# Half-array matmuls first in every second linear unit, with a new merge of the instruction lanes

## The chip, the cores and the metric

The kernel runs on one core of a Trainium2 chip. The metric is the device time of one launch in microseconds (us). A core has five engines that run side by side, each through its own fixed list of instructions: TensorE (PE; matmuls, and its weight loads PEld), VectorE (DVE), ScalarE (ACT), GpSimd (POOL) and SyncE (SP, which only issues transfers here). They wait for each other through semaphores.

## The reference

Four sequences (`B = 4`) of `T = 750` tokens with 192 features go through three blocks; the last two have a residual.

```python
# mixer: 192 -> 384, convolution over 4 tokens, gate, back to 192, normalise
xe = einsum('bld,ed->ble', x, W_in)
h  = silu(conv(xe) + conv_b)
y  = einsum('blf,df->bld', silu(h @ W_x.T) * silu(h @ W_z.T), W_out)
h  = gamma * (y - mean) / (std + EPS) + beta
# causal attention, 12 heads of 16
h  = h + attention(layernorm(h), w_attn, b_attn, w_proj, b_proj)
# three experts of 64 features, each a causal attention, mixed with gate weights
h  = h + experts(layernorm(h), Wqk, Wv, conv_w, glob, Wg1, Wg2, Wp)
```

The convolution gives 749 tokens per sequence, and the kernel stores 749. Of interest here are the linears with 192 inputs: `W_in`, the attention's q, k (unit `qk`), v (`v`) and projection (`p`), the experts' q and k (`fq`), values and gate (`vg`), and `Wp` (`p2`).

## The kernel before

A sample is one sequence; its tokens are six tiles of 125. TensorE contracts over at most 128 rows, so 192 inputs are one **whole** contraction over 128 rows (`W[:, 0]`, plane 0 of the weights) and one **half** contraction over 64 (plane 1). The 64 remaining features are stored twice over: the first half of the tokens in partitions 0 to 63, the second half in 64 to 127 (the tiles `xT`, `nT`, `nT2`, `yT` have width `T + HALF`). So two half matmuls, one on rows 0 to 63 of the array and one on rows 64 to 127, work on different tokens and can run side by side.

A **unit** is what fills one or two of the six PSUM banks that serve as a ring. `features_of` makes a unit of 128 output features for all tokens (units `xe`, `qk`, `fq`, three of each per sample), `tokens_of` one of two token tiles (units `v`, `p`, `vg`, `p2`, three each). Both issue, in this order: two whole matmuls (start of accumulation), two half ones (end). That is 21 units per sample, 84 in the program. A float32 matmul goes through the array in two passes, so the profile shows two MATMUL and two LDWEIGHTS records per matmul. By `features_of` the whole ones stand under L702 and the half ones under L706, by `tokens_of` under L715 and L719.

Other units that matter here: `xt`, `nt` and `n2` are transposes (L668, L672, L673) ahead of a linear; `xg`, `zg` (L682) and `y` (L693) are the mixer's other products; `s1` are scores whose row maxima VectorE takes (L738, L740; experts L730, L732), `mt` their transpose (L838, L841), `s2` the scores again for the exponential (L758; experts L755, L756), `pv` the products with the values (L771), `yt` the transposed result (L779).

**What sets the order.** Every engine walks the same list `ORDER` and takes its own part of each step. `ORDER` is a merge of ten lanes, written out as letters with counts in a string: `m` and `n` are the mixer of samples 0, 2 and of 1, 3; `s`, `t`, `e` first scores, transposed maxima with their round trip through DRAM (`md`), second scores; `v` products; `f` the experts' preparation; `o` the output; `b`, `l` two single steps. The order within a lane is fixed; the string says how the lanes interleave. Ring banks are given out in the order of the units (`banks_in_turn`): a unit takes the banks that have been owned longest, and TensorE waits until their previous owner has been emptied by ScalarE or VectorE.

The steps that the prediction follows: `cv` (convolution taps, VectorE), `th`, `h` (its tanh and gate), `g` (POOL), `m0`, `n0`, `m1`, `n1` with `r0`, `r1` (normalisations on VectorE with POOL), whose result `hn` is what `nt` transposes; `sp` (VectorE splits q and k into three bfloat16 parts), `pw` (SP writes them to `stackd`, twelve transfers for `n` = 0 and 1), `ld` (SP reads the stacks back into `qs`, `ks`), then `s1`.

Of the kernel before, what the change touches and what calls it, by code (L numbers as in the profile page):

```python
# [227 lines left out]
v e s e v e t e t v e n v e n6 v e v e2 v e3 n e2 n2 v e2 v e2 n2 b n v2 e2 l n5 v n7 m n2 s13 v s m2 v t2 n m3
n2 m4 s3 m e3 s e2 n e s2 e v e n s e s e s2 v e2 m s v e s2 v e s m v2 t2 m n2 v m2 n2 m3 v2 e2 v f2 e v f e2
f2 v f5 e3 v e s2 m2 f m f m s e f m s3 f2 m s f b f5 m2 f m3 f2 s f5 s f2 m2 f2 m s2 f2 s3 v n v s2 e s5 m t s3  # L230
e s m4 t m3 e t2 m v s2 e v e m3 t s m v e2 v m e4 m3 e m4 v e2 s v e s m f t f e f2 m v2 f2 e2 m2 v m3 l v m e
m7 e m s v s v s4 v e2 m s2 v e v e s3 v2 e2 s t v s2 v e t s2 v e v e t2 v e s3 v e v s2 e m v2 e m s3 m v e m
v e s2 v e v e s e2 s v e s e2 v e2 v e2 s v e2 o t2 o v2 e2 o2 v2 e2 v o v2 e m s o s2 v2 f5 e2 m e v f2 e f3 e
m2 f2 s3 f s f5 s2 f v e2 f2 v e2 f2 s3 v s2 v f6 b n3 f e2 t n v2 n3 t f e2 n5 f e n v e f n4 e2 n3 e v e3 f n4
v e v e s2 f s2 n f6 e n3 s n2 s n s n v2 n e t2 s6 n s l t2 s4 n4 e n3 s t v n2 s e v n2 v s e n v e s2 n v e v
e s2 n3 v2 e2 v n s v e n v e n2 v e s2 n t v e s2 n s2 n2 t2 n3 v e v n3 e n v2 e v e v e v e n3 v e3 v n2 v e4
n v e2 o e n3 v e2 o v e v e n s3 o s2 o s2 n v2 s n s v s n s2 o s o v s2 n t s2 v s2 v t e s e v e2 v e s e s
e s e s4 v e s e v t e2 v e t v e v e v e2 v e5 v f4 e2 v f4 e2 v e v f2 e l f8 s4 f6 s4 f s6 f v t f8 v t e v f
s2 e2 s e s e f e2 f e v e2 s f v e2 s v e s t v f s e f s4 v2 t s2 v b e2 f v2 t s2 v f v f4 v f4 s v e v e s v
e f2 v e t v e f t v e f2 v2 e v t e v e v e v e v e f7 v2 e v e v e v e f3 v f9 s8 t s3 v s3 f2 v t3 e2 o s f v  # L240
e s v e s v e s v e f v e v e o t f4 t v2 e v e v e v e v e v o e v2 e v e v e v e v2 o v o8
# [1273 lines left out]
```

How the kernel before makes its waits and increments, by code:

```python
            def run():  # L574
                for b, key in ORDER:
                    st, what = key[:2]
                    r, u = SPACE[b], int(b == B - 1)
                    if key == ("M", "x"):
                        if b >= 2:
                            sp.wait_ge(*filled_at(HAD_SPACE[b], ("M", "xt", NK - 1)))
                        sp.dma_start(source[b][0:PW, :, :], tokens(x, b)[0:PW]).then_inc(x_in.of(b), 16)
                        if b:
                            sp.dma_start(source[b][PW:P, :, :], tokens(x, b)[PW:P]).then_inc(x_in.of(b), 16)
                    elif what == "pw":
                        n = key[2]
                        sp.wait_ge(*split.at(b, 4 * (n + 1)))
                        for p0, rows_, tile, to in SEGMENTS[n]:
                            for at, count, part, spread in QRUNS if tile < NK else KRUNS:
                                own = parts[r][p0:p0 + rows_, n % 2]
# [4 lines left out]
                    elif what == "ld":  # L596
                        g = key[2]
                        last = steps("A", "s2", {"M0": 0, "A2": 1, "M1": NG - 1}[f"{st}{g}"])[-1]
                        if st == "A":
                            sp.wait_ge(*filled_at(b, last))
                        elif b:
                            sp.wait_ge(*filled_at(b - 1, last))
# [10 lines left out]
                        g = key[2]
                        sp.wait_ge(*emptied_at(b, (st, "mt", g)))
                        if st != "F":
```

## Time and profile before

| | |
|---|---|
| median of three runs | 719.18 us (715.15 to 719.43) |
| profiled execution, its time | 716.11 us |
| its span | 712.9 us |
| TensorE busy | 654.7 us (92%) |
| VectorE, ScalarE, GpSimd busy | 489.9, 308.0, 180.8 us |
| mean granted TensorE clock | 0.964 |

The span is from the first to the last instruction; some 3 us of the time lie around it. A busy TensorE is not one at its peak: a matmul's record lasts longer than its turn in the array, so the distance from one start to the next is what a matmul costs. The granted clock is a share of 2.4 GHz; at 0.5 it is 1.2 GHz.

### The profile page before, as it was taken

How to read it: one execution, taken by the hardware profiler on the slowest of the kernel's cores; microseconds unless marked ns; L12 is line 12 of the kernel's file. 1: busy time of each engine (PE TensorE's matmuls, PEld its weight loads, DVE VectorE, ACT ScalarE, POOL GpSimd, SP SyncE). 2: the span in 40 equal slices, each digit the busy share in tenths (PEclk: the TensorE clock that was granted, in tenths of full speed). 3: DMA queues.
4: the chain of work that ended last, by engine and by line, in shares of the span. 5: the costliest groups of instructions: out<-in, count | busy, mean ns of one | idle time of the engine just before them, and what ended most of it. 6: DMA issues, size and time to landing. Idle time of an engine off the chain costs nothing.

```text
span 712.9 us, 11051 instructions
## 1 busy us (share of the span) xinstructions
PE 654.7 (92%) x4152; PEld 394.0 (55%) x4152; DVE 489.9 (69%) x1047; ACT 308.0 (43%) x443; POOL 180.8 (25%) x295
## 2 busy tenths in 40 slices
PE   7799797998999999999999999999999869997897
PEld 4357474443555556466564555765564434664675
DVE  2796559748889678888467875894684495833752
ACT  3332220472447443732746752235526745356242
POOL 3025121160015414512223122431202502431110
PEclk9999897899899999999999999999999989999799
DMA  7300084107233000280230000205710200000002
GB/s 217 81 0 1 10 203 113 34 3 194 69 86 77 1 0 4 57 198 10 67 98 2 2 1 0 68 1 132 195 35 3 65 2 2 2 3 0 2 2 65
DMA packets 30587, 37.52 MB, mean 53 GB/s; under 512 B 5223, under 2 KB 30003, under 8 KB 30408
## 3 DMA queue, kind: packets, MB, share of 16 engines
q1 hardware_dynamic: 29989, 36.46, 20.1%
q8 instruction: 33, 0.54, 0.3%
q10 hardware_dynamic: 547, 0.37, 0.2%
q14 instruction: 18, 0.15, 0.1%
HBM read 20.48 MB, written 16.34 MB: 52 GB/s over the span
## 4 chain that ended last, share of the span: by engine, by line
PE 63%; DVE 21%; ACT 7%; POOL 4%; issue 4%; DMA 1%; ACTq 0%; DVEq 0%; POOLq 0%
PE acc L771 13%; PE ps L682 10%; PE ps L758 5%; PE ps L702 5%; PE ps L738 5%; PE ps L715 4%; DVE m L1236 4%; PE ps L706 3%; PE ps L719 3%; DVE m L1232 3%; PE ps L730 2%; PE ps L755 2%; PE ps L779 2%; PE ps L756 2%; DVE cv L1155 2%
## 5 line engine op out<-in xcount | busy, mean ns | idle before, releaser
L1430 POOL TENSOR_SCALAR_AFFINE_SELECT pt<-pt 125x500 f32<-125x500 f32 (+1 forms) x144 | 75.6, 528 | 360.6 <-ACT pt L973 277.0
L973 ACT ACTIVATE pt<-ps 125x750 f32<-125x750 f32 (+4 forms) x168 | 105.0, 656 | 114.9 <-PE ps L756 67.8
L738 PE MATMUL ps<-ks,qs 96*128 96x500 bf16 (+3 forms) x384 | 90.0, 324 | 11.7 <-DVE m L1236 6.6
L682 PE MATMUL ps<-cv,W 128*128 128x375 f32 x288 | 94.5, 484 | 1.0 <-DVE gT L1167 0.7
L1232 DVE TENSOR_REDUCE m<-ps 125x1 f32<-125x625 f32 (+1 forms) x96 | 79.2, 865 | 16.6 <-PE ps L740 15.7
L758 PE MATMUL ps<-qs,ks 98*128 98x250 bf16 (+3 forms) x384 | 76.2, 308 | 6.8 <-DVE m L1236 2.1
L1236 DVE TENSOR_REDUCE m<-ps 125x4 f32<-125x500 f32 (+2 forms) x72 | 70.4, 1019 | 13.7 <-PE ps L740 13.6
L682 PEld LDWEIGHTS ps<-cv,W 128*128 128x128 f32 x288 | 54.0, 191 | 38.0 <-issue 2.6
L977 ACT ACTIVATE pt<-ps 125x1000 f32<-125x1000 f32 (+1 forms) x72 | 59.7, 864 | 31.0 <-PE ps L758 30.5
L771 PE MATMUL acc<-pt,vaug 125*32 125x250 f32 (+3 forms) x960 | 67.1, 394 | 3.2 <-POOL pt L1430 3.0
L771 PE MATMUL acc<-pt,v 125*65 125x250 f32 (+3 forms) x240 | 65.6, 388 | 2.9 <-POOL pt L1430 2.8
L740 PE MATMUL ps<-mask_q,idb 125*128 125x125 bf16 x288 | 59.7, 228 | 0.0
L738 PEld LDWEIGHTS ps<-ks,qs 96*128 96x128 bf16 x384 | 33.0, 102 | 43.3 <-DVE m L1236 10.7
L758 PEld LDWEIGHTS ps<-qs,ks 98*128 98x128 bf16 x384 | 28.7, 99 | 43.9 <-issue 12.5
L1228 DVE TENSOR_REDUCE mf<-ps 125x1 f32<-125x126 f32 (+2 forms) x72 | 41.3, 604 | 8.0 <-PE ps L732 7.3
L1395 POOL TENSOR_TENSOR gT<-gT,sg 128x750 f32<-128x750 f32 x12 | 21.1, 1761 | 100.4 <-DVE sg L1167 100.4
L947 ACT ACTIVATE tg<-ps 128x750 f32<-128x750 f32 x24 | 19.1, 796 | 61.6 <-PE ps L682 61.4
L771 PEld LDWEIGHTS acc<-pt,vaug 125*32 125x32 f32 x960 | 24.4, 109 | 34.5 <-issue 19.9
L755 PE MATMUL ps<-qa,ka 128*128 128x500 f32 (+2 forms) x96 | 40.9, 428 | 0.0
L1155 DVE SCALAR_TENSOR_TENSOR cv<-xe,Cc,cv 128x750 f32<-128x750 f32 x36 | 38.2, 1061 | 3.6 <-DVE cv L1150 0.5
L771 PEld LDWEIGHTS acc<-pt,v 125*65 125x65 f32 x240 | 28.9, 139 | 20.5 <-issue 11.6
L989 ACT ACTIVATE ysb<-acc 128x750 f32<-128x750 f32 (+1 forms) x24 | 19.0, 792 | 48.1 <-PE acc L771 47.8
(191 smaller groups left out, 1080.6 us busy)
## 6 DMA issues: line engine op xcount, KB each, us to landing
stackd<-parts SPq DMA_DIRECT2D x16, 281.2 KB, 3.7
qs<-stackd SPq DMA_DIRECT2D x8, 562.5 KB, 5.0
ks<-stackd SPq DMA_DIRECT2D x8, 562.5 KB, 6.4
stackd<-parts SPq DMA_DIRECT2D x8, 421.9 KB, 3.5
stackd<-parts SPq DMA_DIRECT2D x16, 140.6 KB, 3.5
qs<-stackd SPq DMA_DIRECT2D x8, 281.2 KB, 3.6
ks<-stackd SPq DMA_DIRECT2D x8, 281.2 KB, 4.9
xin<-x_dram SPq DMA_DIRECT2D x3, 504.0 KB
```

The source lines that it names most:

```text
L682: mm = nc.tensor.matmul(d[0:m, C1 + s:C1 + s + HALF], w[k], src[k][:, s:s + HALF], start=(k == 0), stop=(k == n - 1))
L738: nc.tensor.matmul(d[0:WL, c + s:c + e], qs[0:STACK, SLOT[g], h + k, P * i:P * i + WL], ks[0:STACK, SLOT[g], h + k, s:e], start=True, stop ...
L740: mm = nc.tensor.matmul(d[0:WL, c + P * i:c + z0], idb[0:P, 0:WL], mask_q[:, 0:P], start=False, stop=True)
L755: nc.tensor.matmul(dst, ka[:, g, P * i:P * i + WL], qa[:, g, s:e], start=True, stop=False)
L758: mm = nc.tensor.matmul(d[0:WL, c + s:c + e], ks[:, SLOT[g], h + k, P * i:P * i + WL], qs[:, SLOT[g], h + k, s:e], start=True, stop=True)
L771: mm = nc.tensor.matmul(acc[m0:m1, C0 + s:C0 + e], w, pt[:, i % 2, h, s:e], start=(i == 0), stop=(P * (i + 1) == e))
L973: ins = nc.scalar.activation(pt[:, i % 2, h, a0:T], ring(b, key)[0:P, c:c + T - a0], ACT.Exp, scale=HD ** -0.5 if st == "F" else DH ** -0.5)
L977: ins = nc.scalar.activation(pt[:, i % 2, h:h + heads, P * i:T], ring(b, key)[0:P, :].rearrange("p (h c) -> p h c", h=heads)[:, :, 0:T - P ...
L1155: nc.vector.scalar_tensor_tensor(cv[r][:, n, :], xe[r][:, n, k:k + T], Cc[:, w + k:w + k + 1], cv[r][:, n, :], ALU.mult, ALU.add).then_inc ...
L1232: ins = nc.vector.tensor_reduce(m3[:, n % 2, c:c + 1], ring(b, key)[0:P, C0:C0 + z0], AX.X, ALU.max)
L1236: ins = nc.vector.tensor_reduce(m3[:, n % 2, 0:HG * NT].rearrange("p (h t) -> p h t", t=NT)[:, h:h + heads, i], ring(b, key)[0:P, :].rearr ...
L1430: nc.gpsimd.affine_select(out=diag, in_=diag, compare_op=ALU.is_ge, fill=0.0, base=0, pattern=[[0, diag.shape[1]], [1, P]], channel_multip ...
```

## The change

A unit's key holds its number (`key[2]`: 0, 1 or 2). With an odd number, the unit now issues its two half matmuls first (they start the accumulation) and its two whole ones last (they end it). Units 0 and 2 are as before. The number of matmuls and their sizes are the same. The string of `ORDER` is new throughout.

```diff
 ORDER = merged("""
-m2 n m15 n m3 n m5 n8 m n m n9 m4 n4 m2 n m20 n m2 n2 m14 n4 m4 n m5 n10 m2 s14 t s6 t e3 s e s e s e s e2 s3 m
...
+m19 n5 m2 n m4 n6 m n6 m3 n6 m n m4 n m14 n2 m7 n2 m8 n m7 b m3 n m4 n m3 n9 s14 t s4 t e s e s e s e s e2 s e s
...
+            def halves(key, whole, half):
+
+                first = key[2] % 2
+                for n in range(2):
+                    (half if first else whole)(n, True)
+                for n in range(2):
+                    mm = (whole if first else half)(n, False)
+                return mm
+
             def features_of(b, key, o, src):
 
                 d = ring(b, key)
-                for n in range(2):
+
+                def whole(n, first):
                     c = C1 + HALF * n
-                    nc.tensor.matmul(d[:, c:c + HALF], W[:, 0, o:o + KA], src[:, HALF * n:HALF * (n + 1)],
-                                     start=True, stop=False)
-                for n in range(2):
+                    return nc.tensor.matmul(d[:, c:c + HALF], W[:, 0, o:o + KA], src[:, HALF * n:HALF * (n + 1)],
+                                            start=first, stop=not first)
+
+                def half(n, first):
                     c = C1 + HALF * n
-                    mm = nc.tensor.matmul(d[:, c:c + HALF], W[KB * n:KB * (n + 1), 1, o:o + KA],
-                                          src[KB * n:KB * (n + 1), T:T + HALF], start=False, stop=True)
-                return mm
+                    return nc.tensor.matmul(d[:, c:c + HALF], W[KB * n:KB * (n + 1), 1, o:o + KA],
+                                            src[KB * n:KB * (n + 1), T:T + HALF], start=first, stop=not first)
+                return halves(key, whole, half)
```

`tokens_of` is changed in the same way. Three places show what stands in a row; x2 is two matmuls.

TensorE, sample 0's `qk` and `v` (from `nT_0`), with sample 1's `xg`, `zg` (from `cv_1`) between. Before:

```order
39 L702 MATMUL ps<-nT_0,W 128x375 x2
40 L706 MATMUL ps<-nT_0,W 128x375 x2
41 L702 MATMUL ps<-nT_0,W 128x375 x2
42 L706 MATMUL ps<-nT_0,W 128x375 x2
43 L682 MATMUL ps<-cv_1,W3 128x375 x18
44 L702 MATMUL ps<-nT_0,W 128x375 x2
45 L706 MATMUL ps<-nT_0,W 128x375 x2
46 L715 MATMUL ps<-W,nT_0 125x192 x2
47 L719 MATMUL ps<-W,nT_0 125x192 x2
```

With the change (L712 and L727 are whole, L717 and L732 half):

```order
35 L712 MATMUL ps<-nT_0,W 128x375 x2
36 L717 MATMUL ps<-nT_0,W 128x375 x4
37 L712 MATMUL ps<-nT_0,W 128x375 x4
38 L717 MATMUL ps<-nT_0,W 128x375 x2
39 L682 MATMUL ps<-cv_1,W3 128x375 x12
40 L727 MATMUL ps<-W,nT_0 125x192 x2
41 L732 MATMUL ps<-W,nT_0 125x192 x4
42 L727 MATMUL ps<-W,nT_0 125x192 x4
43 L732 MATMUL ps<-W,nT_0 125x192 x2
```

Three `qk` units that alternated six times now have three alternations inside, and six of the eighteen L682 matmuls (one unit, sample 1's `zg` 1) have gone ahead of this place. TensorE just before it, between `y` of sample 0 and the transposes of `hn`; the piece of the difference:

```order
 L693 MATMUL ps<-W,gT 125x192 x18
-L682 MATMUL ps<-cv,W 128x375 x12
+L682 MATMUL ps<-cv,W 128x375 x18
 L668 MATMUL ps<-idf,hn 128x125 x6
 L672 MATMUL ps<-idf,hn 128x125
```

That unit now stands between `y` and the transposes. ScalarE, at the start of the program (L926 and L939 empty `xe`, L938 and L951 are the tanh of `cv`). Before:

```order
8 L926 ACTIVATE xe_0<-ps 128x750 x3
9 L938 ACTIVATE tg_0<-cv_0 128x750
10 L906 ACTIVATE xT_1<-ps 128x750
11 L906 ACTIVATE xT_1<-ps 128x375
12 L938 ACTIVATE tg_0<-cv_0 128x750 x2
13 L926 ACTIVATE xe_1<-ps 128x750 x3
```

With the change:

```order
9 L951 ACTIVATE tg_0<-cv_0 128x750
10 L919 ACTIVATE xT_1<-ps 128x750
11 L919 ACTIVATE xT_1<-ps 128x375
12 L939 ACTIVATE xe_1<-ps 128x750 x2
13 L951 ACTIVATE tg_0<-cv_0 128x750 x2
14 L939 ACTIVATE xe_1<-ps 128x750
```

Two of sample 1's three `xe` units are emptied ahead of sample 0's last two tanh instead of behind them.

## Rows read from the trace of the kernel before

**Rows 1.** The page: TensorE's busy tenths and granted clock in 40 slices of 17.8 us.

```profile
PE   7799797998999999999999999999999869997897
PEclk9999897899899999999999999999999989999799
```

**Rows 2.** TensorE in order of time: start us, us, line, tile, count [idle before <-releaser].

```profile
184.25 1.53 PE L702 MATMUL ps<-xT,W 128*128 128x375 f32 x4
...
186.54 1.53 PE L702 MATMUL ps<-xT,W 128*128 128x375 f32 x4
...
108.12 0.92 PE L715 MATMUL ps<-W,nT 128*125 128x192 f32 x4
...
109.50 0.23 PE L738 MATMUL ps<-ks,qs 96*128 96x125 bf16 x1
```

**Rows 3.** The same view, stretches without a change of array shape, and what follows.

```profile
85.72 11.61 PE L682 MATMUL ps<-cv,W 128*128 128x375 f32 x36
97.17 1.42 PE L702 MATMUL ps<-nT,W 128*128 128x375 f32 x4
...
100.93 6.09 PE L693 MATMUL ps<-W,gT 128*125 128x192 f32 x36
106.86 0.81 PE L715 MATMUL ps<-W,nT 128*125 128x192 f32 x4
```

**Rows 4.** Inside one unit: PE and PEld in windows of some ns around 185.3 to 186.2.

```profile
185.31 0.48 PE L702 MATMUL ps<-xT,W 128*128 128x375 f32 x1
185.71 0.30 PEld L706 LDWEIGHTS ps<-xT,W 64*128 64x128 f32 x4 [0.53 <-issue]
185.71 0.58 PE L706 MATMUL ps<-xT,W 64*128 64x375 f32 x2
186.13 0.48 PE L706 MATMUL ps<-xT,W 64*128 64x375 f32 x2
```

**Rows 5.** VectorE and TensorE around the first layer norm, 72 to 85 us.

```profile
72.54 0.91 DVE L1167 SCALAR_TENSOR_TENSOR sg<-tg,ps 128x750 f32<-128x750 f32 x1
76.23 1.48 PE L668 MATMUL ps<-idf,hn 125*128 125x125 f32 x6 [4.19 <-DVE hn L1068]
79.63 2.84 PE L702 MATMUL ps<-nT,W 128*128 128x375 f32 x4 [0.67 <-ACT nT L906]
83.43 1.53 PE L702 MATMUL ps<-nT,W 128*128 128x375 f32 x4
```

**Rows 6.** Busy time by stretch: us, PE, PEld, DVE, ACT, POOL, granted clock, DMA share, GB/s.

```profile
27.00:34.00 7.00, 7.00 (x18) 3.56 (x19) 4.09 (x9) 1.30 (x2) 0.00 (x0) 0.76 0.01 2
76.30:82.80 6.50, 5.83 (x18) 3.73 (x20) 0.63 (x1) 1.28 (x2) 0.00 (x0) 0.50 0.00 0
100.00:120.00 20.00, 17.61 (x112) 12.06 (x111) 18.53 (x41) 1.84 (x4) 5.45 (x11) 0.92 0.69 173
```

**Rows 7.** VectorE and TensorE at the start, 25 to 36 us.

```profile
25.19 1.92 DVE L1160 SCALAR_TENSOR_TENSOR cv<-tg,cv 128x750 f32<-128x750 f32 x2
26.87 1.57 PE L702 MATMUL ps<-xT,W 128*128 128x375 f32 x4 [3.14 <-ACT xe L926]
29.92 1.62 PE L682 MATMUL ps<-cv,W 128*128 128x375 f32 x2
...
35.75 0.94 DVE L1167 SCALAR_TENSOR_TENSOR gT<-tg,ps 128x750 f32<-128x750 f32 x1 [4.21 <-ACT tg L947]
```

**Rows 8.** SyncE's queue, 84 to 110 us, and a row of the page on these transfers' landing.

```profile
87.59 8.94 SPq L594 DMA_DIRECT2D stackd<-parts  x12
99.28 0.48 SPq L609 DMA_DIRECT2D ks<-stackd  x1
...
ks<-stackd SPq DMA_DIRECT2D x8, 562.5 KB, 6.4
```

**Rows 9.** TensorE in order of time, at waits of later stages.

```profile
568.88 0.21 PE L738 MATMUL ps<-ks,qs 96*128 96x125 bf16 x1 [0.54 <-DMA ks<-stackd]
...
661.02 0.44 PE L730 MATMUL ps<-ka,qa 128*128 128x126 f32 x1 [5.19 <-DVE kb L1328]
```

More of the change, by code:

```diff
@@ L226 @@
 ORDER = merged("""
-m2 n m15 n m3 n m5 n8 m n m n9 m4 n4 m2 n m20 n m2 n2 m14 n4 m4 n m5 n10 m2 s14 t s6 t e3 s e s e s e s e2 s3 m
[L228 to L241, printed above, removed]
+m19 n5 m2 n m4 n6 m n6 m3 n6 m n m4 n m14 n2 m7 n2 m8 n m7 b m3 n m4 n m3 n9 s14 t s4 t e s e s e s e s e2 s e s
@@ new lines @@
+e s3 v e s e v e t e v e v e v t e v n5 e n e v n4 e5 v e n3 e v e2 n2 m v2 e2 l n7 m n4 v2 m2 v m n2 s14 n t m2
+t n3 m n2 m s3 e s2 e s e s2 e s e s3 e m v e2 s e s e m v e t e m t m3 v e v e m3 v e2 n e v m n e n v e n e m3
+v2 e s2 v f2 e s2 v f3 v2 f e f2 e s v e2 f b m s m f3 m s2 m s f4 s f s m2 f2 s2 f5 m2 f m s f6 m2 f2 s5 f2 s2
+m2 f s t s3 f v s e m4 v e t m2 v m2 t e s4 v e2 m2 v e2 m3 e3 m3 v e2 m3 s v e m e v t2 f e t m2 f3 v e l m2 v2
+e m12 v e s v s4 m v e2 s2 v e v e s3 v2 e2 v t s2 v e s2 v e s m v e t v e t2 s2 v2 s e2 s3 v2 e s v e s2 v e
@@ L242 @@
+s f2 b e3 s3 v e s e v f t2 e2 v f e v e v e v e2 v f e5 v e f2 e v e2 v e v e f3 l f8 s2 f4 s5 f2 s7 f v2 t2 f8
+e3 v s2 e2 s e s2 e2 f2 v e s e v s f e2 s2 v t s e s f2 v t e s5 v2 t2 e f v s2 v2 t2 f e v2 f3 v2 f3 e v f e v
+e v e v e v e f5 v2 e v e v e f v e v e v e f6 v2 e v e v e v e f6 v f8 v s6 f2 t s5 t s4 f v e s e t s v e s f
+v e v e o v e f4 t v e v e o t v2 e v e v e t v e v e v o e v2 e v e v e v e v2 o v o8
 """)
@@ L708, in features_of, with whole @@
-                return mm
+                    return nc.tensor.matmul(d[:, c:c + HALF], W[KB * n:KB * (n + 1), 1, o:o + KA],
+                                            src[KB * n:KB * (n + 1), T:T + HALF], start=first, stop=not first)
+                return halves(key, whole, half)
             def tokens_of(b, key, src, o, width):
                 d = ring(b, key)
-                for n in range(2):
+                def whole(n, first):
                     i = key[2] + NT // 2 * n
-                    nc.tensor.matmul(d[0:P, 512 * n:512 * n + width], src[:, P * i:P * (i + 1)], W[:, 0, o:o + width],
-                                     start=True, stop=False)
@@ L717, in tokens_of, with half @@
-                for n in range(2):
+                    return nc.tensor.matmul(d[0:P, 512 * n:512 * n + width], src[:, P * i:P * (i + 1)],
+                                            W[:, 0, o:o + width], start=first, stop=not first)
+                def half(n, first):
                     c = T + P * key[2]
-                    mm = nc.tensor.matmul(d[0:P, 512 * n:512 * n + width], src[KB * n:KB * (n + 1), c:c + P],
-                                          W[KB * n:KB * (n + 1), 1, o:o + width], start=False, stop=True)
@@ L721, in tokens_of @@
-                return mm
+                    return nc.tensor.matmul(d[0:P, 512 * n:512 * n + width], src[KB * n:KB * (n + 1), c:c + P],
+                                            W[KB * n:KB * (n + 1), 1, o:o + width], start=first, stop=not first)
+                return halves(key, whole, half)
             def maxima_scores(key, d):
```

5 lines of the change are left out of this document (added).

## Prediction

> **What bounds the kernel now.** I read the page first. TensorE is busy 92% of the span, and its digits are 9 nearly throughout the middle, from about 200 to 560 us; the low digits stand at the start and in the last quarter, and the granted clock dips at the same places [rows 1]. So TensorE's own instructions set the time in the middle; at the ends it waits. Next I read TensorE in order of time. What a matmul costs there is the distance to the next start, so the price of a change of array shape is to be read from distances, not from busy time. The largest idle stretches of TensorE are 5.19 us before 661.02 [rows 9], 4.19 us before 76.23 [rows 5] and 3.14 us before 26.87 [rows 7]; between 180 and 560 us none reaches 0.7 us.
>
> **The price of a switch.** One `xe` unit begins at 184.25 and the next at 186.54: 2.29 us [rows 2]. In a run of equal whole matmuls 36 passes take 97.17 - 85.72 = 11.45 us, 0.318 us each [rows 3]. The unit has four whole passes and two pairs of half passes, each pair side by side: six turns, 6 x 0.318 = 1.91 us. The other 0.38 us are two changes, whole to half and half to whole, 0.19 us each. Where they sit: the last whole pass starts at 185.31 and the half ones at 185.71, 0.40 us later instead of 0.318; the second pair starts at 186.13, 0.42 us later [rows 4]. So a change makes the next weight load wait until the array has taken its last column (0.09), and then that load itself (0.10) is no longer hidden. The units by tokens agree: 109.50 - 108.12 = 1.38 us [rows 2] against six turns of 5.93/36 = 0.165 us [rows 3], 0.99 us; two changes cost 0.39 us.
>
> The Trainium skill, page "TensorEngine Tiling", section "Key Properties", says that changing the tiling mode drains TensorE, while going to another tile of the same mode does not; the trace agrees, with 0.19 us for each change. A rule of the same notes speaks against a part of the gain and is a rival below.
>
> **The change part by part.** *Fewer switches.* A half segment of one unit now touches that of the next where an even unit 0 and its unit 1 are neighbours on TensorE. I counted them in the new order: fifteen pairs (`xe` of samples 0 and 1, `qk` of 0 and 1, `v` of 0, `vg` of all four, `fq` of 1 and 2, `p` of 2 and 3, `p2` of 0 and 3). 84 half segments become 69; each one less saves two changes. 15 x 0.385 = 5.8 us of TensorE's work. A unit 1 that stands alone costs what it did: half-whole has as many changes as whole-half. What lies beside other work: the two `xe` pairs (the start runs at the pace of the convolution on VectorE), sample 3's `vg` pair (it stands before the 5.19 us hole, which ends with VectorE's `kb` [rows 9] and only grows), and half of sample 2's `fq` pair (its follower waits 0.54 us for a stack anyway [rows 9]). That leaves 11.5 x 0.385 = 4.4 us, 0.8 of it (`qk` and `v` of sample 0) within the next term, so **3.6 us** elsewhere. Changes of shape in the products over 32 columns (L771) are as many in both orders, so they give nothing.
>
> *The first 110 us.* (a) Sample 1's `xe` 2 starts at 26.87 because its banks are emptied behind sample 0's last two tanh [rows 7]; in the new order they are emptied ahead, and the unit can follow its forerunner. Then `xg` 0 can start when VectorE's `h` ends, 25.19 + 1.92 = 27.1, instead of 29.92: 2.8 us. VectorE sat idle for 4.21 us before 35.75, waiting for just this unit [rows 7], so it comes forward too, and its new order empties `xg` 1 three taps earlier, which keeps TensorE's ring from filling up. The granted clock was 0.76 from 27 to 34 [rows 6], so 7 x 0.24 x 2 = 3.4 us ran at 1.2 GHz and cost 1.7; with 1.5 us idle in place of 3.1 most of that should go too. I take 2.8 + 1.4 = 4.2 us; bounds 0 (VectorE's chain of taps catches up with it) and 4.5. (b) TensorE is idle for 4.19 us before the transposes of `hn` [rows 5]. The new order puts a `zg` unit there, 12 x 0.318 = 3.8 us of work that stood behind. Its banks were those of `y`, emptied long before, and `hn` isn't later, since the one instruction that moves ahead of its last steps, `sg` (0.91 us), stood among them already [rows 5]. (c) After the idle stretch the granted clock is 0.50, 1.2 GHz, from 76.3 to 82.8 [rows 6]. The transposes and the first `qk` ran in it: 83.43 - 79.63 = 3.80 us [rows 5] for a unit of 2.29, and 2.6 for twelve transpose records of 1.3. If TensorE is busy up to there the clock should hold: 2.8 us. (d) The two pairs, 0.8. Together 4.2 + 3.8 + 2.8 + 0.8 = 11.6 us by the first scores, which started at 109.50 [rows 2]. But these wait for stacks too: twelve writes are issued from 87.59 on for 8.94 us, the last read at 99.28 for 0.48, and such a read lands 6.4 us after its issue [rows 8], at 106.2. The chain to it begins with `qk` 0 and is earlier by (a) and (c), 7.0 us: 99.2. So **10.3 us**; bounds: 3.8 + 0.8 = 4.6 (the ring and the clock as before), and 11.6.
>
> *What the new order costs.* Between sample 0's first transposed maxima and the second scores that need their round trip stand 1.1 us fewer of TensorE's matmuls (the `s1` of row tile 3 come later), and one normalisation step of sample 1 (`m1`, about 0.9 us of VectorE) comes behind the first maxima, where VectorE is busy 18.53 of 20 us [rows 6]. I count both in full, **+1.9 us**; least 0. For the other stages I compared, in both orders, how much of TensorE's work stands between each step and the one that needs it (maxima to transposes, second scores to products, products to results, a bank's owner to the next): the distances are alike, so I count nothing, with 3 us to either side.
>
> **Sum**, against the profiled execution's own 716.11 us: 716.1 - 3.6 - 10.3 + 1.9 = 704.1 us. The median of the runs shown is 3.1 us above that execution and the lowest 1.0 below; I add 1 us for it and predict **705 us**.
>
> **The rivals.** *Only the switches pay.* The holes of the start come back elsewhere, since VectorE is busy 18.53 of 20 us from 100 to 120 [rows 6]: an earlier TensorE would only wait longer for maxima. Then 716.1 - 4.4 = 711.7 us. Against: that stretch starts with the first scores, so all of it moves.
>
> *The second half unit doesn't run on.* No row shows two half units in a row. If its weights had to wait for the matmul on the same rows, the wait and the load of a switch (0.19) would stay once per pair, and the pairs would give half: 705 + 2.2 = 707 us. The page "TensorE: Matmul & The Clock Gate" of the Trainium skill, section "The mechanism", says that a weight load overlaps with running matmuls only on other row groups. Against it: the four half loads lie within 185.71 and 186.01, so the loads of the second passes run while both halves of the first pass, 0.58 us long, still occupy all rows [rows 4]; the rule would have them wait until 186.13 or so.
>
> *Nothing of the start arrives*, and of the pairs only those in the busy middle: 716.1 - 2.6 = 713.5.
>
> *Slower.* The place is the layer norm of samples 1 to 3: VectorE's steps to `hn` now stand among maxima and emptying in another way. If `hn` comes over 3 us after TensorE is ready, the case of 76.23 repeats: 4.2 us idle and 2.8 us of low clock, 7 us each [rows 5, 6]. Three times is 21 us: 705 + 21 = 726; from the second on (719) it ends above the profiled time before. Against: in both orders about as much of TensorE's work stands between `y` and those transposes, and the clock digits between 200 and 560 us show no fall [rows 1].
>
> That the change doesn't do what it says is excluded by the order: half matmuls stand four in a row.
>
> **How the numbers follow.** The forecast has 0.50, from 700 to 711: the bounds of the start (+5.7, -1.3) and 3 us for the rest of the order, not both at their ends. Still better, below 700, 0.05. Only the switches 0.13; halves that don't run on 0.12; nothing of the start 0.14; slower 0.06. One per cent, about what a measurement of this kernel can tell from no change, is 7.2 us: below 712.0 counts as faster. The forecast, the better case, the halves and half of the first rival lie there: 0.50 + 0.05 + 0.12 + 0.07 = 0.74. Within 1%: 0.06 + 0.14 = 0.20. Slower: 0.06. The range leaves out the slower case and the tail below: 698 to 715.
>
> **What the profile would show.** L717 four in a row, with starts of one pair to the next 0.32 us apart across the units and 2.29 + 2.29 - 0.38 = 4.20 us for two units; `xg` 0 at about 27 us; no idle TensorE before the transposes of `hn` near 72 us and a granted clock of 1.00 behind it; the first scores at about 99 us, behind a short wait for `ks`; the rest shifted as a whole. The prediction is wrong if TensorE's idle time moves to the maxima between 100 and 200 us, or if the clock falls at other places.

## The result and the profile after

The median of 13 executions fell from 717.87 to 711.13 us; the ratio is **0.992, 95% interval 0.9898 to 0.9941**. Faster, by 0.8%, where the forecast of 705 us meant 1.5% against the profiled execution and 2% against the median shown. The time lies within the range given (698 to 715), but the gain is about half of what was forecast. The profiled execution of the changed kernel took 707.84 us (span 705.7, mean clock 0.971); it is the fastest of the 13, so its distance of 8.3 us to the profiled one of before is too large. All numbers below that compare kernels by time use many executions; those that compare traces are said to be from one execution each. Lines of the changed kernel are later by 10 to 13: L702 is L712, L706 is L717, L715 is L727, L719 is L732, L738 is L751, L1160 is L1173.

The page, TensorE's busy tenths and granted clock [rows 1]:

```profile
PE   7899897898888999999999999999999979997797
PEclk9999997998999999999999999999999978999899
```

The first slices have gone up by a tenth in two places, but from 176 to 229 us there are three digits of 8 where there were nines, and one more stands from 123 to 141 us. TensorE around `qk` of sample 1, first in the run `e2_order_only` (new order, no half unit first), then in the changed kernel (start us, us, line, tile, count):

```profile
153.06 1.48 PE L712 MATMUL ps<-nT,W 128*128 128x375 f32 x4
154.47 0.90 PE L717 MATMUL ps<-nT,W 64*128 64x375 f32 x4
155.30 1.53 PE L712 MATMUL ps<-nT,W 128*128 128x375 f32 x4
156.76 0.90 PE L717 MATMUL ps<-nT,W 64*128 64x375 f32 x4
157.59 0.65 PE L668 MATMUL ps<-idf,xin 125*128 125x125 f32 x4
```

```profile
150.68 1.48 PE L712 MATMUL ps<-nT,W 128*128 128x375 f32 x4
152.10 1.53 PE L717 MATMUL ps<-nT,W 64*128 64x375 f32 x8
153.56 1.53 PE L712 MATMUL ps<-nT,W 128*128 128x375 f32 x4
154.92 0.48 PE L668 MATMUL ps<-idf,xin 125*128 125x125 f32 x3
```

The second half unit runs on: its eight half passes make four turns (a turn is one whole pass, or two half passes side by side), and from 152.10 to 153.56 they take 1.46 us, which is 4 x 0.318 and one change of 0.19. The two units take 4.53 us in `e2_order_only` and 4.24 with the change: 0.29 less. That is not all that a pair saves: a change costs 0.09 us ahead of the first pass in the new shape and 0.10 us between that pass and the next [rows 4], and a distance that ends with the follower's first start leaves out the 0.10. Where another linear unit stands behind the pair, the whole can be read. Sample 0's three `qk` units and the product behind them, first and last line, in `e2_order_only` and then with the change, where they begin with the row at 77.29 below:

```profile
78.53 1.50 PE L712 MATMUL ps<-nT,W 128*128 128x375 f32 x4 [0.71 <-ACT nT L919]
...
85.37 1.53 PE L682 MATMUL ps<-cv,W 128*128 128x375 f32 x4
```

```profile
83.73 0.58 PE L682 MATMUL ps<-cv,W 128*128 128x375 f32 x1
```

6.84 us become 6.44: 0.40 less, where 0.385 was forecast.

TensorE at the places of rows 5 and 7, and at the first scores (in brackets: idle time before, and what ended it):

```profile
29.31 2.13 PE L682 MATMUL ps<-cv,W 128*128 128x375 f32 x6 [1.78 <-DVE cv L1173]
...
75.08 0.86 PE L668 MATMUL ps<-idf,hn 125*128 125x125 f32 x6 [1.81 <-DVE gT L1180]
...
77.29 1.50 PE L712 MATMUL ps<-nT,W 128*128 128x375 f32 x4 [0.71 <-ACT nT L919]
...
102.09 0.22 PE L751 MATMUL ps<-ks,qs 96*128 96x125 bf16 x1
```

and by stretch (us, PE, PEld, DVE, ACT, POOL, granted clock, DMA share, GB/s):

```profile
10.00:20.00 10.00, 9.61 (x36) 4.99 (x36) 4.96 (x8) 3.29 (x5) 0.00 (x0) 0.83 0.63 205
76.00:83.00 7.00, 6.29 (x28) 3.21 (x26) 2.31 (x4) 2.92 (x4) 4.03 (x2) 1.00 0.00 1
```

The idle 4.19 us before the transposes of `hn` are 1.81, the transposes' six records end in 0.86 us instead of 1.48, and the clock behind them is 1.00 instead of 0.50 [rows 5, 6]. The first scores start 7.4 us earlier than 109.50 [rows 2], the products at 158 us 8.8 us earlier than their counterparts. After that the lead melts. Two new holes (stretches in which TensorE is idle) stand before sample 2's `xg` and `zg`; VectorE, read ahead of the first, does maxima (L1249) and the experts' layer norm (L1081) between the convolution's last products (L1173):

```profile
226.91 4.02 PE L682 MATMUL ps<-cv,W 128*128 128x375 f32 x12 [2.27 <-DVE cv L1173]
...
235.28 3.10 PE L682 MATMUL ps<-cv,W 128*128 128x375 f32 x9 [1.06 <-ACT ff L1019]
```

```profile
219.88 1.20 DVE L1249 TENSOR_REDUCE m<-ps 125x2 f32<-125x1000 f32 x1
220.99 0.66 DVE L1081 TENSOR_SCALAR ynf<-h,mv,rs 125x192 f32<-125x192 f32 x2
221.56 0.93 DVE L1173 SCALAR_TENSOR_TENSOR cv<-tg,cv 128x750 f32<-128x750 f32 x1
222.41 1.20 DVE L1249 TENSOR_REDUCE m<-ps 125x2 f32<-125x1000 f32 x1
223.52 3.23 DVE L1173 SCALAR_TENSOR_TENSOR cv<-tg,cv 128x750 f32<-128x750 f32 x1
```

A third comes before both, at the products; GpSimd, which ends it, had itself waited for ScalarE's exponential:

```profile
200.47 0.63 PE L784 MATMUL acc<-pt,vaug 125*32 125x250 f32 x8 [1.15 <-POOL pt L1443]
...
199.33 2.37 POOL L1443 TENSOR_SCALAR_AFFINE_SELECT pt<-pt 125x500 f32<-125x500 f32 x2 [1.30 <-ACT pt L990]
```

A point that every order passes in the same way is the wait for a stack that stood at 568.88 [rows 9]:

```profile
565.53 0.21 PE L751 MATMUL ps<-ks,qs 96*128 96x125 bf16 x1 [0.30 <-DMA ks<-stackd]
```

It starts 3.35 us earlier than in the kernel before: of the lead of 8.8 us, 5.5 are gone. The question for the experiments was what took them, and what the pairs are worth.

### The profile page after: what moved, and what is told of

Its sections match the earlier page's. It is cut to its first block, busy times and chain, and to the rows that moved or that the text cites. A ratio compares the mean times of both kernels' runs of the same rounds, so it can differ in the third digit from the quotient of the medians.

```text
span 705.7 us, 11067 instructions
## 1 busy us (share of the span) xinstructions
PE 647.9 (92%) x4152; PEld 391.6 (55%) x4152; DVE 487.5 (69%) x1047; ACT 306.6 (43%) x443; POOL 179.1 (25%) x295
## 4 chain that ended last, share of the span: by engine, by line
PE 60%; DVE 22%; ACT 9%; issue 4%; POOL 2%; DMA 1%; SPq 0%; ACTq 0%; DVEq 0%; POOLq 0%
PE acc L784 12%; PE ps L682 10%; DVE m L1249 5%; PE ps L771 5%; PE ps L751 5%; PE ps L712 4%; PE ps L727 4%; DVE m L1245 3%; PE ps L732 3%; PE ps L717 3%; PE ps L693 2%; ACT pt L986 2%; PE ps L792 2%; PE ps L768 2%; PE ps L769 2%
## 5 line engine op out<-in xcount | busy, mean ns | idle before, releaser
L986 ACT ACTIVATE pt<-ps 125x750 f32<-125x750 f32 (+4 forms) x168 | 104.6, 656 | 117.0 <-PE ps L769 66.5
L751 PE MATMUL ps<-ks,qs 96*128 96x500 bf16 (+3 forms) x384 | 91.4, 326 | 11.2 <-DVE m L1249 5.7
L682 PE MATMUL ps<-cv,W 128*128 128x375 f32 x288 | 93.5, 480 | 5.2 <-DVE cv L1173 4.1
L1249 DVE TENSOR_REDUCE m<-ps 125x4 f32<-125x500 f32 (+2 forms) x72 | 70.1, 1017 | 9.4 <-PE ps L753 9.2
L682 PEld LDWEIGHTS ps<-cv,W 128*128 128x128 f32 x288 | 53.6, 189 | 40.9 <-issue 3.5
L751 PEld LDWEIGHTS ps<-ks,qs 96*128 96x128 bf16 x384 | 33.2, 101 | 41.4 <-DVE m L1249 12.9
L753 PEld LDWEIGHTS ps<-mask_q,idb 125*128 125x128 bf16 x288 | 29.8, 103 | 14.1 <-issue 4.6
```

The source lines that it names most:

```text
L682: mm = nc.tensor.matmul(d[0:m, C1 + s:C1 + s + HALF], w[k], src[k][:, s:s + HALF], start=(k == 0), stop=(k == n - 1))
L751: nc.tensor.matmul(d[0:WL, c + s:c + e], qs[0:STACK, SLOT[g], h + k, P * i:P * i + WL], ks[0:STACK, SLOT[g], h + k, s:e], start=True, stop ...
L753: mm = nc.tensor.matmul(d[0:WL, c + P * i:c + z0], idb[0:P, 0:WL], mask_q[:, 0:P], start=False, stop=True)
L986: ins = nc.scalar.activation(pt[:, i % 2, h, a0:T], ring(b, key)[0:P, c:c + T - a0], ACT.Exp, scale=HD ** -0.5 if st == "F" else DH ** -0.5)
L1249: ins = nc.vector.tensor_reduce(m3[:, n % 2, 0:HG * NT].rearrange("p (h t) -> p h t", t=NT)[:, h:h + heads, i], ring(b, key)[0:P, :].rearr ...
```

## The experiments

The two orders have taken exactly the same steps after 56, 215, 254 and 812 of their 1232 steps, so an order can be spliced there from pieces of both. In the traces TensorE reaches step 215 near 153 us, step 254 near 190 and step 812 near 475. "Old" and "new" are such pieces; "by parity" is the change's rule. Ratios are to the kernel before, whose executions were timed again beside each group of runs, with 95% intervals:

| run | 1-215 | 216-254 | 255-812 | 813-end | half first | ratio |
|---|---|---|---|---|---|---|
| e1_halves_only | old | old | old | old | parity | 0.9972 (0.9949-0.9995) |
| e12_new_first_56 | new to 56 | old | old | old | parity | 0.9928 (0.9907-0.9949) |
| e10_new_start_no_pairs | new | old | old | old | none | 0.9904 (0.9872-0.9936) |
| e4_new_start | new | old | old | old | parity | 0.989 (0.9846-0.9933) |
| e9_new_start_all_pairs | new | old | old | old | all | 0.9867 (0.9829-0.9905) |
| e6_new_to_254 | new | new | old | old | parity | 0.9889 (0.9862-0.9917) |
| e5_new_ends | new | old | old | new | parity | 0.9889 (0.9858-0.9919) |
| e13_new_start_new_middle | new | old | new | old | parity | 0.999 (0.9967-1.0013) |
| the change | new | new | new | new | parity | 0.992 (0.9898-0.9941) |
| e2_order_only | new | new | new | new | none | 0.9932 (0.9905-0.9959) |
| e3_all_pairs | new | new | new | new | all | 0.9907 (0.9875-0.994) |
| e11_earlier_h | new | new | 3 steps moved | new | parity | 0.9937 (0.9907-0.9967) |
| e14_new_middle | old | old | new | old | parity | 1.0071 (1.0043-1.0099) |
| e7_old_start | old | new | new | new | parity | 1.0047 (1.0025-1.0069) |
| e8_spread_halves | old | old | old | old | half at both ends | 1.021 (1.0181-1.0239) |

### What the pairs are worth: e1, e2, e3

e1 is the change with the old string of `ORDER`; e2 takes the rule out (first diff); e3 follows what TensorE did last (second):

```diff
-                first = key[2] % 2
+                first = 0
```

```diff
-                first = key[2] % 2
+                first = (b, key) in HALF_FIRST
```

`HALF_FIRST` holds the units whose forerunner on TensorE is a linear that ended with its half matmuls. A **pair** is two such neighbours whose half segments touch.

> The kernel before with the matmul helpers of the change and its own old order: unit numbers 1 and 3 of a linear begin with the half-array passes. In this order that makes 12 pairs of neighbours out of the 15 of the new order. Theory A (switches lie on TensorE's path): 12 x 0.43 us less TensorE work per pair, the figure read at three units of qk in the changed kernel, is 5.2 us, three quarters of it on the path: 717.9 - 3.9 = 714.0, ratio 0.9946. Theory B (pairs only move slack to the next wait): 717 or more, ratio 0.999.

> The changed kernel's order with every unit beginning with its whole-array matmuls, as before: the merge alone. Theory A (given back: the start of the new order gains 8 to 9 us and its later part loses about 5 us, and the pairs give the rest): 711.1 + 15 x 0.43 x 0.75 = 715.9, ratio to the kernel before 0.997. Theory B (the pairs are worth nothing and all of the 6.7 us is the order): 711, ratio 0.991.

> The changed kernel's order; a unit begins with the half-array passes whenever the unit ahead of it on TensorE was a linear that ended with them, instead of by its number's parity. Changes of shape that touch a half segment go from 137 to 127. Theory A (0.19 us per change, on the path): 10 x 0.19 to 0.22 = 1.9 to 2.2 us less work, 1.5 us on the path: 709.6, ratio to the kernel before 0.9888. Theory B (nothing): 711.1, ratio 0.991.

e1: 715.65 us median, 0.28% or 2.0 us faster, half of what A said; the interval leaves A just out and takes B just in. e2: 711.75 us, 0.9932; A's 0.997 is out, B's 0.991 in. e3: 710.31 us, 0.9907, close to B's 0.991; A's 0.9888 lies in the interval too, so it decides nothing. So the merge alone makes most of the gain, and the pairs 0.1 to 0.3% by these three. What a pair saves can be read from the traces. Tokens of `p` in the old order, before and in e1:

```profile
364.64 0.86 PE L715 MATMUL ps<-W,yT 128*125 128x192 f32 x4
365.43 0.59 PE L719 MATMUL ps<-W,yT 64*125 64x192 f32 x4
365.95 0.92 PE L715 MATMUL ps<-W,yT 128*125 128x192 f32 x4
366.80 0.59 PE L719 MATMUL ps<-W,yT 64*125 64x192 f32 x4
367.32 0.65 PE L758 MATMUL ps<-qs,ks 98*128 98x500 bf16 x3
```

```profile
366.83 0.86 PE L727 MATMUL ps<-W,yT 128*125 128x192 f32 x4
367.63 0.92 PE L732 MATMUL ps<-W,yT 64*125 64x192 f32 x8
368.47 0.92 PE L727 MATMUL ps<-W,yT 128*125 128x192 f32 x4
369.23 0.75 PE L771 MATMUL ps<-qs,ks 98*128 98x500 bf16 x4
```

2.68 us become 2.40: 0.28, read to the follower's first start, as 0.29 for 375 columns. The changed kernel set against e2, whose instructions differ by nothing else, matmul by matmul: of its 15 pairs 7 save 0.29 to 0.30 us by the follower's first start, and four of these, with a third linear unit behind, 0.39 to 0.40 by the next matmul (two of the others 0.34 and 0.35, one still 0.30). 6 save 0 to 0.26, because the follower waits for its banks or its data anyway. Of the other two one lies in a stretch of low clock, and at one the following unit waits longer for its banks. Eight pairs lie between 150 and 600 us; they shorten TensorE by 1.46 us where they stand, and under 0.2 us of it is left at 600 us.

That is the lowest of five such comparisons. From 200 to 550 us, where none of these traces shows a lowered clock, the change against e2 keeps 0.12 us of the 0.96 that its pairs save in place, e1 against the kernel before 0.18 of 0.59, e4 (below) against e10 0.29 of 0.59, e3 against e2 0.70 of 1.35, and e9 against e10 0.95 of 1.17. So between an eighth and four fifths arrives; what decides it was not separated.

### Is TensorE's own time the limit in the middle: e8

```diff
+SPREAD = {(2, ("M", w)) for w in ("xe", "qk", "v")} | {(b, ("F", w)) for b in (0, 1) for w in ("fq", "vg")}
+SPREAD |= {(1, ("A", "p")), (0, ("F", "p2"))}
...
+                if (b, key[:2]) in SPREAD:
+                    return (0, True, True), (0, False, False), (1, False, True), (1, True, False)
```

The entries are (token half, half contraction?, start of accumulation?).

> The kernel before, with the passes of 27 linear units between 180 and 600 us in the order half, whole, whole, half (12 of 375 columns, 15 of 192): each changes the array's shape four times instead of two, and its two half passes no longer run side by side. Worked out from the trace of before, a unit of 375 columns is longer by 0.32 + 0.3 = 0.6 us, one of 192 by 0.16 + 0.2 = 0.36 us: 12.6 us of TensorE time in all. Theory A (TensorE's own passes set the time in the middle, as I forecast with three quarters of them on the path): +9.5 to +12.6 us, 726.5 to 729.5, ratio 1.013 to 1.018. Theory B (what the pairs show: a saving or a cost of a few tenths is made up at TensorE's next wait for banks, a quarter or less arrives): +1 to +3 us, 718 to 720, ratio 1.001 to 1.004.

732.48 us, ratio 1.021 (1.0181 to 1.0239): 15.1 us slower, just beyond A. Two of the units:

```profile
231.50 0.90 PE L711 MATMUL ps<-yT,W 64*128 64x375 f32 x2
232.32 1.53 PE L714 MATMUL ps<-yT,W 128*128 128x375 f32 x4
233.78 0.89 PE L711 MATMUL ps<-yT,W 64*128 64x375 f32 x2
234.61 0.33 PE L747 MATMUL ps<-ks,qs 96*128 96x375 bf16 x1
...
372.06 0.59 PE L725 MATMUL ps<-W,yT 64*125 64x192 f32 x2
372.58 0.92 PE L728 MATMUL ps<-W,yT 128*125 128x192 f32 x4
373.42 0.59 PE L725 MATMUL ps<-W,yT 64*125 64x192 f32 x2
373.94 0.86 PE L670 MATMUL ps<-idf,yna 125*128 125x125 f32 x6
```

3.11 us instead of 2.29, and 1.88 instead of 1.38. Units that stand alone cost that much more. Where two or three of the changed units follow each other, the last half pass of one and the first of the next run side by side, and the unit adds less: at 366 us one of 192 columns takes 1.63 us. Taken unit by unit, from the start of the matmul ahead to that of the one behind, e8's trace is longer by 18.5 us over the 27 units, and it falls behind by 17.9 us between 160 and 430 us; both figures hold some low clock, since from 178.2 us on TensorE runs 10.2 us at 1.2 GHz, against 6.8 us in the kernel before. So the mechanism of A holds: nearly all that is *added* to TensorE there arrives. Together with the pairs: TensorE is the bound, but by a small margin. Lengthen it, and nearly all of it counts; shorten it, and a part of it, at times most, is lost again in the waits behind.

### Where the merge gains and where it loses: e4, e6, e7, e5

The edit is in the string alone. For e4, the row in which new and old order meet:

```diff
-e s3 v e s e v e t e v e v e v t e v n5 e n e v n4 e5 v e n3 e v e2 n2 m v2 e2 l n7 m n4 v2 m2 v m n2 s14 n t m2
...
+v e s e v e t e v e v e v t e v n5 e n e v n4 e5 v e n3 e v e2 n2 m v2 e2 l n5 v n7 m n2 s13 v s m2 v t2 n m3 n2 m4 s3
```

> The changed kernel with a spliced order: its first 215 steps as in the new order, all later steps as in the old order (both orders have taken the same 215 steps at that point, in the middle of the products of sample 0's first two groups). Theory A (the new order's later part gives back 5 us, above all at the layer norm and convolution of samples 1 and 2): the lead of 8.8 us of the start survives, with 3 us for 13 pairs: 717.9 - 8.8 - 2 = 707, ratio 0.985; the idle of 2.27 us before sample 2's xg near 225 us is gone. Theory B (a lead is used up anyway by a wait that does not move, VectorE or the stacks, whatever the order): 711 to 713, ratio 0.991 to 0.993, with new idle stretches in the middle.

> As the run with only the new start, but the new order runs up to step 254 instead of 215 (second maxima and products of sample 0, layer norm and qk of sample 1). Theory A1 (the loss lies in these 39 steps: the lead fell from 8.8 to 6.3 us between 158 and 201 us): lead at 280 us 6.3, time 717 - 6.3 - 0.3 = 710.5, ratio 0.991. Theory A2 (the loss lies only behind them, at the two holes before sample 2's xg): lead at 280 us 8.8, time 708, ratio 0.988.

> The changed kernel with the old order up to step 215 and the new one behind it: the new rest without the new start. Theory A (the start gains 8.8 us and nothing else of it; the new order from 215 to 812 loses 5, and its end gains 3.5): 717 - 0.8 + 5 - 3.5 = 717.5, ratio 1.001, with idle before sample 2's xg as in the changed kernel. Theory B (the new rest is as good as the old one, and a lead of any kind is used up): 714 to 716, ratio 0.997.

> The changed kernel with its order spliced twice: steps 1 to 215 new, 216 to 812 old, 813 to the end new (at both seams the two orders have taken the same steps). In the one-look traces the new order is level with the old one at some 3 us from 300 to 560 us, and gains 3 to 4 us more behind that. Theory A (each part of an order has its own price, and a lead is carried on unchanged, as in the run with only the new start): 717 - 8.8 - 3.5 = 704.5, ratio 0.983. Theory B (the gain at the end came because the new order had lost time ahead of it, and is not to be had by a kernel that is already early there): 708, ratio 0.988.

e4: 707.83 us, 0.989; the interval (0.9846 to 0.9933) holds A's 0.985 and B's 0.991, so the trace decides. It leads by 8.5 us at 137 us and keeps it: 8.8 at 280, 9.1 at 560. The rows that answer to 568.88 and 661.02 [rows 9]:

```profile
560.15 0.21 PE L751 MATMUL ps<-ks,qs 96*128 96x125 bf16 x1 [1.08 <-DMA ks<-stackd]
...
650.95 0.44 PE L743 MATMUL ps<-ka,qa 128*128 128x126 f32 x1 [5.39 <-DVE kb L1341]
```

8.73 and 10.07 us early. Theory B, that a lead is used up by waits that don't move, falls; A named a larger gain than was measured. At the place of the two holes TensorE doesn't wait:

```profile
222.76 4.00 PE L682 MATMUL ps<-cv,W 128*128 128x375 f32 x12
...
229.22 11.19 PE L682 MATMUL ps<-cv,W 128*128 128x375 f32 x35
```

e7: 720.36 us, slower than before, and 0.75% (5.4 us) slower than e1, which differs by the order from step 216 on alone: the new rest costs, by itself, more than A's 1.001 allowed. e6: 708.83 us, 0.9889. Its trace loses 3.8 us between 158 and 201 us (an idle 1.38 us at 182.7, then 6.8 us of low clock), but the timed executions are level with e4. Their interval (0.9862 to 0.9917) holds A1's 0.991 as well as A2's 0.988, so the price of steps 216 to 254 stays open: none is seen, and up to some 3 us could hide. e5: 709.11 us, 0.9889, as B says: no gain from the new end is seen where the middle is old. In its trace the lead falls from 5.1 us at 450 us to 2.3 at 560 and is 5.5 at 700: the new end first loses and then regains.

### The middle: e13 and e14

> New order in steps 1 to 215 and 255 to 812, old order in 216 to 254 and from 813 on, halves by parity; its twin has the new start alone (ratio 0.989). Theory A (the loss lies in the middle, 255 to 812): lead at 560 us 4 to 5 us instead of 9, ratio 0.994 to 0.996. Theory B (it lies in steps 216 to 254, or at the end): lead at 560 us 8 to 9 us, ratio 0.988 to 0.990.

> New order in steps 255 to 812 alone, halves by parity; its twin has the old order throughout (ratio 0.9972). Theory A (the loss lies in the middle): 3.5 to 5 us slower than the twin, ratio 1.002 to 1.004, and idle of 1 to 3 us before sample 2's xg. Theory B (it lies elsewhere): ratio 0.996 to 0.998.

e13: 716.44 us, 0.999 against 0.989 of its twin e4; at 560 us its trace, 6.7 us ahead at 158, is 2.2 us behind the kernel before, where A named a lead of 4 to 5. e14: 722.01 us, 1.0071 against 0.9972 of e1. Both say **1.0%, 7.1 us, for steps 255 to 812 in the new order**, more than A named (the 95% interval of either difference is some 3 us to each side). TensorE in e14 has the same three holes as the changed kernel:

```profile
210.05 0.63 PE L784 MATMUL acc<-pt,vaug 125*32 125x250 f32 x8 [1.15 <-POOL pt L1443]
...
236.47 4.02 PE L682 MATMUL ps<-cv,W 128*128 128x375 f32 x12 [2.27 <-DVE cv L1173]
...
244.85 2.47 PE L682 MATMUL ps<-cv,W 128*128 128x375 f32 x7 [1.07 <-ACT ff L1019]
```

They sum to 4.5 us; against the kernel before its trace falls back by about 6 us between 158 and 280 us and is flat from there to 560. Low clock is not the rest of it in this trace: from 190 us, where the new middle begins, to 280 us both traces have a granted clock of 1.00, and TensorE is busy for 82.7 us against 87.0 before.

In e13's trace, though, two stretches at 1.2 GHz lie in the middle (6.8 us from 186.5 on, 3.4 from 230.9 on, at its hole before `xg`), so in some executions the clock may add to the loss.

With the middle new, the new end does gain: from 0.999 (e13) to 0.992 (the change, which also has 216 to 254 new), 5.0 us, and from 1.0071 (e14) to 1.0047 (e7, the same step with the old start), 1.7 us; with the middle old, nothing is seen (e5). So the end can return part of what the middle lost, and its price is not one number: it hangs on what stands ahead.

### One hole closed: e11

```diff
-v2 e s2 v f2 e s2 v f3 v2 f e f2 e s v e2 f b m s m f3 m s2 m s f4 s f s m2 f2 s2 f5 m2 f m s f6 m2 f2 s5 f2 s2
...
+s2 v f2 m2 f v2 f e f m f e s v e2 f b s f3 s2 m s f4 s f s m2 f2 s2 f5 m2 f m s f6 m2 f2 s5 f2 s2 m2 f s t s3 f v s e
```

The three `m` behind `b` in the old row are the three steps; the lines of the string break at other places.

> The changed kernel with three steps moved in its order: the last two products of sample 2's convolution on VectorE (and the tanh between them) stand 12 to 14 steps earlier, ahead of the maxima of sample 1's second group. TensorE's own order is the same. Theory A (TensorE's idle 2.27 us before sample 2's xg, and part of what the new order gives back, come from where VectorE does these): the idle is gone or under 0.5 us, ratio to the kernel before 0.989, 2 us below the changed kernel. Theory B (VectorE is full there, so the maxima come as much later as the products come earlier, and TensorE waits for banks instead): idle of 1 to 2 us at the scores ahead of it, ratio 0.992 as the changed kernel.

```profile
223.14 0.39 PE L751 MATMUL ps<-ks,qs 96*128 96x500 bf16 x1 [0.80 <-DVE m L1249]
...
225.89 4.05 PE L682 MATMUL ps<-cv,W 128*128 128x375 f32 x12
...
234.30 2.16 PE L682 MATMUL ps<-cv,W 128*128 128x375 f32 x6 [1.07 <-ACT ff L1019]
```

The 2.27 us are gone; 0.80 us here and 0.36 us at 219.68 have come in their place, at the scores, as B says. Set against the changed kernel matmul by matmul it gains 1.3 us from 220 to 330 us. The time, 712.22 us, 0.9937 (0.9907 to 0.9967), shows nothing of it and leaves A's 0.989 out: 1.3 us is below what 12 executions resolve here, and later in this trace 1.7 us were lost again near 342 us, where the clock is at 1.2 GHz for 3.4 us. That the hole comes from VectorE's order is shown; that closing it pays is not.

### The start, split: e12 and e10, and the best version: e9

> New order up to step 56 (the convolutions of samples 0 and 1 and sample 0's first three gates), old order behind it, halves by parity: step (a) of the forecast alone, without the zg unit ahead of the first layer norm's transposes. Theory A (my sum: the emptied banks are worth 4.2 us less 1.9 for weights and clock at the start; the zg unit and the clock behind it are a gain of their own): idle of 4.2 us before the transposes of hn and a granted clock of 0.50 behind it as in the kernel before; lead at 137 us 2.5 to 4 us instead of 8.7; ratio 0.994 to 0.996. Theory B (the earlier banks are the whole gain): lead 6 us or more, ratio 0.990.

> The order with the new start and the old rest, every unit beginning with the whole-array passes: what the first 215 steps are worth by themselves. Theory A (the start's order is worth the idle time it fills and the clock it holds, read as 6.4 us at 158 us in the run with the new order alone; the rest carries it): 717 - 6.5 = 710.5, ratio 0.991, and 2 to 3 us above the same order with 13 pairs. Theory B (the pairs do next to nothing anywhere): level with it, ratio 0.989. Theory C (the start's lead needs the pairs, the two qk units above all): 713, ratio 0.994.

> The order with the new start (215 steps) and the old rest, and a unit begins with its half-array passes whenever the linear unit ahead of it on TensorE ended with them: 135 changes of shape that touch a half segment instead of 141. Theory A (an undisturbed pair is worth 0.3 us and two thirds arrive): 3 x 0.3 x 0.67 = 0.6 us below the same order by parity, ratio to the kernel before 0.988, the fastest so far with it. Theory B (further pairs cost as much as they bring, since a unit's first bank is written later): ratio 0.989 to 0.991.

e12: 712.57 us, 0.9928, that is 0.44% or 3.2 us faster than e1 by the first 56 steps alone (2.2 us to either side). The hole ahead of the transposes and the clock behind it are as before, as A says; B's 0.990 is just out:

```profile
75.77 1.48 PE L668 MATMUL ps<-idf,hn 125*128 125x125 f32 x6 [4.19 <-DVE hn L1081]
```

```profile
75.00:86.00 11.00, 9.57 (x27) 5.50 (x28) 2.90 (x6) 2.17 (x3) 0.00 (x0) 0.53 0.00 0
```

The lead of 2.5 to 4 us at 137 us that A named didn't show in its trace: it is 1.2 us behind the kernel before there and 1.4 ahead of e1's trace, with 17.1 us at 1.2 GHz from 119.5 us on against 13.6 us in two stretches from 117.0 us on in the kernel before. So step (a) rests on the times.

e10: 709.3 us, 0.9904: the start's order without any pair is worth 6.9 us, 3.2 by step (a), 3.7 by the rest of it. The lead at 137 us (9.5 us in its trace) needs no pairs, so C falls; between A and B (0.991 and 0.989) the interval of 0.9872 to 0.9936 can't tell. e9: 707.0 us, 0.9867 (0.9829 to 0.9905): the new start, the old rest, and every possible pair. Its median is 4.1 us below the change's and 10 below the kernel before; its interval overlaps that of the change at the edge. Of e9, e4 and e10 the order by pairs is as A says, but none of the steps between them is resolved singly.

## Why the prediction was wrong in size and right in part

- **The price of a switch.** Right. 0.385 us per saved half segment were forecast, and three `qk` units in a row with one pair in them are shorter by 0.40. Read to the follower's first start a pair saves 0.28 to 0.30, since the 0.10 us of a change that lie behind the first pass fall outside; with followers that aren't linear units the whole was 0.30 to 0.35. The 0.38 us in a unit of 2.29 are right, and so is each inner change: 0.19, 1.46 us for four turns and one change. The sign named, 4.20 us for two units, came out as 4.24.
- **Fifteen pairs, three quarters on the path, 3.6 us.** Mis-sized, and a step that failed too: the price holds, but less of it arrives than the three quarters (4.4 us with the two pairs of the start). Five comparisons by time of fewer and more pairs (1 to 0.9972; 0.9932 to 0.992 and to 0.9907; 0.9904 to 0.989 and to 0.9867) give 0.1 to 0.4%, 1.7 us in the mean; only the first excludes zero by itself, and they share runs, so the mean is not five times as sure. I took nine tenths of busy TensorE for the proof that every tenth of a microsecond arrives [rows 1]. e8 shows that it is the bound; the pairs show that other waits stand close behind it.
- **The first 110 us, 10.3 us less 1.9.** Right in mechanism and nearly in size. By the products at 158 us the trace leads by 8.8 us, 8.4 forecast; timed over many executions the new start is worth 6.9 us without pairs (e10), and 9.1 us between e7 and the change. (a), 4.2 us: 3.2 measured by e12. (b) and (c), 6.6 us: 3.7 by times; the idle went from 4.19 to 1.81 us, not to 0.4, and ends with VectorE's `gT` (74.09 to 75.02 us), the step right behind `hn`, for which TensorE did not wait before; the clock held as forecast. `xg` 0 came at 29.31, not 27, and the first scores at 102.09, not 99, without the wait for `ks`: in this execution the first `W_in` matmuls ran at a clock of 0.83 and everything was 1.9 us late by 18 us.
- **"For the other stages ... the distances are alike, so I count nothing".** This is the step that failed. Those stages were put at nothing, with 3 us to either side; the new order costs 7.1 us in steps 255 to 812 (e13, e14), of which the end gives some back. I compared TensorE's work between a step and its user, and left out what stands on the other engines between the same two steps. For the largest hole that is shown: sample 2's last products of the convolution stood on VectorE behind maxima and the experts' layer norm, and with these moved (e11) the 2.27 us are gone, though 1.16 us of idle time come back at the scores. The two others, 1.15 and 1.06 us, end with GpSimd, itself behind ScalarE's exponential, and with ScalarE's emptying of `fq`; no run moved those. The prediction's own sign of failure, idle time between 100 and 200 us, named the right thing a little too early: the holes end at 200.5, 226.9 and 235.3 us.
- **The second half unit doesn't run on** (rival): false, 0.32 us per turn across the units. The page "TensorE: Matmul & The Clock Gate" of the Trainium skill, section "The mechanism", says that a weight load overlaps with running matmuls only where the row group differs (it also names a background weight buffer as a case). The trace doesn't agree with the first: the loads of the next half passes start at 152.52 and 152.83, with the half matmuls on the same rows. The whole passes could have told it beforehand: 36 in a row keep 0.318 us [rows 3], each with a load of its own on all rows.
- **Only the switches pay**, 711.7 us (rival): the time came out there, 711.13, for another reason. The pairs gave about a fourth of the gain by the mean of the five comparisons, and the new order the rest.
- **Nothing of the start arrives**: false by e4 and e10. **Slower, by the layer norm of samples 1 to 3**: that place stayed quiet, but the kind of loss, VectorE's steps regrouped, was the right one; e7 is such a kernel, and it is slower.

Added up from the table: start -6.9, middle +7.1, pairs about -1.7, the end and steps 216 to 254 about -5 (0.999 to 0.992): -6.5 us, against -6.7 between the medians and -5.7 by the ratio. That it comes out is no test, since the last term is itself the difference of e13 and the change; with e14 and e7 in their place it would be -1.7. Held against the forecast (pairs -4.4, start -9.5, its cost +1.9, the rest 0), 2.7 us of what is missing are the pairs, 2.1 the later stages after what the end gave back, and 0.7 the start. What remains open is why the end gains more or less with what stands ahead of it, and what the middle's 7.1 us hold beyond the three holes (4.5 us).

## What to carry to other kernels

Splice old and new order where both have taken the same steps, and each piece can be timed by itself; but try it with more than one neighbour, since a piece's price can hang on what stands ahead (the middle cost 7.1 us twice, the end gave 0, 1.7 and 5.0 us). The fastest kernel here (e9, 0.9867, not clear of e4) keeps the new start and the old rest. When an order moves, compare the work between a result and its user on *every* engine that feeds it, not only on the busiest. And on an engine that is busy 92%, added work can count nearly in full while a small saving counts only in part: before counting on one, look for what waits a few tenths of a microsecond behind it.

## What the runs showed of the hardware

- Half-array passes of two units in a row keep the pace of whole ones (0.318 us a turn for 375 columns), though weight loads start while matmuls on the same rows run (152.52 and 152.83 us in the changed kernel). A half pass that has no partner on the other rows costs a full turn: in e8 a lone unit of 375 columns has eight turns, 8 x 0.318 = 2.54, and its 3.11 us leave 0.57: two changes of 0.19 inside, the 0.10 of the one ahead and the 0.09 of the one behind.
- Executions of one kernel differ by 1%, and the longer ones mostly show a lower mean clock: the 13 of the changed kernel lie between 707.8 us (0.971) and 715.2 us (0.959). In every trace here the clock falls to 1.2 GHz at the same four places: around the idle 2.15 us before the first transposed maxima (near 115 us in the changed kernel), near 168, near 575 and near 655 us, for 3.4 to 17.1 us, which differs between executions. Other falls, as at 186 us in e6 or 342 us in e11, come and go.
- The mean clock over executions was 0.962 for the kernel before, 0.968 for the new order alone (e2) and for the new start alone (e10), but 0.963 for e4 and 0.960 for e1. A part of what a filled hole gives may be clock; the runs don't show how much.
